# The exponential of a score unit in two pieces of 512 columns, each bank given back on its own

## What was changed

The one activation of 1024 columns becomes two of 512 columns, one per head. Each of the two P2 matmuls now signals by itself that its scores are there, and each exponential waits for its own half. P1, when it takes over a buffer from P2, waits ahead of its first matmul for the exponential of the first head only, and ahead of its second matmul for that of the second. The other waits on the two semaphores count twice as far, and P2 still waits once for the whole maximum.

```diff
             def ring(unit):
 
+                return wide[PLACE[unit] % 3]
+
+            def free_half(unit, e):
+
                 i = PLACE[unit]
                 if i >= 3:
                     kind, n = UNIT[i - 3]
-                    pe.wait_ge(s_exp if kind == "P2" else s_Sred, n + 1)
-                return wide[i % 3]
+                    if kind == "P2":
+                        pe.wait_ge(s_exp, 2 * n + e + 1)
+                    elif e == 0:
+                        pe.wait_ge(s_Sred, n + 1)
...
                 for e in range(2):
+                    free_half(("P1", n), e)
                     rows = slice(TILE * e, TILE * e + MROW)
...
                 for e in range(2):
+                    free_half(("P2", n), e)
                     rows = slice(TILE * e, TILE * e + ROWS)
-                    last = nc.tensor.matmul(dst[:, e * QC:(e + 1) * QC], kq[rows, g % 2, 1, kt // NQ, pr, kt % NQ * P:(kt % NQ + 1) * P],
-                                            kq[rows, g % 2, 0, qc, pr], start=True, stop=True)
-                last.then_inc(s_ST, 1)
+                    nc.tensor.matmul(dst[:, e * QC:(e + 1) * QC], kq[rows, g % 2, 1, kt // NQ, pr, kt % NQ * P:(kt % NQ + 1) * P],
+                                     kq[rows, g % 2, 0, qc, pr], start=True, stop=True).then_inc(s_ST, 1)
...
                 if half == 0:
-                    pe.wait_ge(s_exp, 2 * (step + 1))
+                    pe.wait_ge(s_exp, 4 * (step + 1))
...
                 if slot >= 0:
-                    act.wait_ge(s_ST, slot + 1)
                     step, pr = slot // 2, slot % 2
                     if pr == 0 and step >= 2:
 
                         act.wait_ge(s_pv, 2 * (step - 1))
-                    nc.scalar.activation(probs[:, step % 2, 2 * pr:2 * pr + 2, :], wide[PLACE["P2", slot] % 3][:, :].rearrange("p (e c) -> p e c", e=2),
-                                         ACT.Exp, scale=float(1.0 / np.sqrt(HD))).then_inc(s_exp, 1)
+                    for e in range(2):
+                        act.wait_ge(s_ST, 2 * slot + e + 1)
+                        nc.scalar.activation(probs[:, step % 2, 2 * pr + e, :], wide[PLACE["P2", slot] % 3][:, e * QC:(e + 1) * QC],
+                                             ACT.Exp, scale=float(1.0 / np.sqrt(HD))).then_inc(s_exp, 1)
```

More of the change, by code:

```diff
@@ L387, in _ @@
                         if g >= 2:
-                            sp.wait_ge(s_ST, SLOTS * (g - 1))
+                            sp.wait_ge(s_ST, 2 * SLOTS * (g - 1))
                         read_halves(sp, g, c)
```

## The computation

```python
scores = jnp.einsum('bhqd,bhkd->bhqk', q, k) / np.sqrt(HD)
attn = jax.nn.softmax(scores, axis=-1)
out = jnp.einsum('bhqk,bhkd->bhqd', attn, v)
x = layernorm(x + (out.transpose(0, 2, 1, 3).reshape(b, s, HID) @ wo.T + bo))
h = gelu(jnp.einsum('bsd,edh->ebsh', x, Wup) + bup)
y = jnp.einsum('ebsh,ehd->ebsd', h, Wdown) + bdown
x = layernorm(x + jnp.einsum('bse,ebsd->bsd', cw, y))
```

## Baseline

| | before |
|---|---|
| time, median of 3 (lowest to highest) | 2469.54 us (2462.46 to 2485.71) |
| profiled execution: its time, its span | 2467.15 us, 2465.4 us |
| busy over the span | PE 2288.5 us (93%), DVE 2054.1 (83%), ACT 1728.9 (70%) |
| 200 to 800 us of the span: busy | PE 599.46, DVE 525.35, ACT 453.32 of 600.00 us; granted TensorE clock 1.00 |
| 800 to 1430 us of the span: busy | PE 629.42, DVE 567.10, ACT 484.93 of 630.00 us; granted TensorE clock 1.00 |
| chain that ended last, by lines touched | L702 23%, L682 17%, L667 12%, L953 1% |
| exponential (L953), 128x1024 | 1024 of them, 1048.5 us, 1025 ns each |
| maximum (L1075), 128x1024 | 1024 of them, 1244.0 us, 1225 ns each |
| matmuls of P2 (L682), 512 columns | 2048 of them, 515.0 us, 499 ns each |

### Its profile

One profiled execution on the slowest core, in us unless ns is written; L12 is line 12 of the kernel. 1 busy time (PEld: TensorE's weight loads), 2 busy tenths in 40 slices (PEclk: granted clock), 3 DMA queues, 4 the chain that ended last, 5 costly groups with the idle time before them and its releaser, 6 DMA issues.

```text
span 2465.4 us, 51719 instructions
## 1 busy us (share of the span) xinstructions
PE 2288.5 (93%) x19228; PEld 1383.3 (56%) x19228; DVE 2054.1 (83%) x3106; ACT 1728.9 (70%) x2430; POOL 543.0 (22%) x499
## 2 busy tenths in 40 slices
PE   6899999999999999999999997844999999999992
PEld 3333333333443333333333333734999999999992
DVE  7889889889879889889889972754889898898995
ACT  2377777777767777777777786314888788888871
POOL 1120120122110120110110024573222222222222
PEclk8699999999999999999999999666999999999996
DMA  7041130130130130230221000245455544555325
GB/s 220 5 104 32 31 97 14 40 108 27 42 96 3 40 99 1 57 83 2 70 70 44 28 2 5 103 147 186 125 127 168 146 122 125 156 126 161 54 50 151
DMA packets 123880, 201.23 MB, mean 82 GB/s; under 512 B 20048, under 2 KB 79952, under 8 KB 117584
## 3 DMA queue, kind: packets, MB, share of 16 engines
q1 hardware_dynamic: 100944, 168.80, 23.4%
q0 software_dynamic: 21888, 28.72, 6.1%
q10 hardware_dynamic: 896, 1.57, 0.3%
HBM read 191.46 MB, written 74.42 MB: 108 GB/s over the span
## 4 chain that ended last, share of the span: by engine, by line
PE 87%; DVE 4%; POOL 3%; issue 2%; ACT 2%; DMA 1%; ACTq 0%; SPq 0%; POOLq 0%; DVEq 0%
PE bank L702 23%; PE wide L682 17%; PE bank L838 14%; PE wide L857 14%; PE wide L667 12%; POOL slots L609 3%; PE bank L731 2%; DVE mpart L1075 2%; PE bank L745 1%; PE wide L823 1%; ACT probs L953 1%; PE bank L721 1%; DVE stat L1340 0%; DVE v_all L1328 0%; PE wide L771 0%
## 5 line engine op out<-in xcount | busy, mean ns | idle before, releaser
L1075 DVE TENSOR_REDUCE mpart<-wide 128x2 f32<-128x1024 f32 x1024 | 1244.0, 1225 | 169.0 <-PE wide L667 153.5
L953 ACT ACTIVATE probs<-wide 128x1024 f32<-128x1024 f32 x1024 | 1048.5, 1025 | 326.8 <-PE wide L682 320.8
L702 PE MATMUL bank<-probs,vw 128*20 128x256 f32 x8192 | 646.0, 387 | 4.0 <-ACT part L944 0.6
L682 PE MATMUL wide<-kq 50*128 50x512 f32 x2048 | 515.0, 499 | 0.8 <-DVE mpart L1075 0.8
L667 PE MATMUL wide<-kq 48*128 48x512 f32 x2048 | 471.1, 457 | 19.8 <-DVE mpart L1075 18.7
L682 PEld LDWEIGHTS wide<-kq 50*128 50x128 f32 x2048 | 191.4, 184 | 408.8 <-issue 258.1
L857 PE MATMUL wide<-x_r,w_r 128*128 128x256 f32 x2880 | 402.3, 286 | 6.4 <-DVE w_r L1232 4.9
L838 PE MATMUL bank<-w_r,h_r 128*128 128x256 f32 x2880 | 384.3, 283 | 1.1 <-DVE free L1280 1.1
L857 PEld LDWEIGHTS wide<-x_r,w_r 128*128 128x128 f32 x2880 | 369.8, 194 | 7.0 <-issue 5.1
L838 PEld LDWEIGHTS bank<-w_r,h_r 128*128 128x128 f32 x2880 | 362.6, 192 | 1.3 <-DVE free L1280 1.3
L1013 ACT ACTIVATE free<-wide,bup_sb 128x256 f32<-128x256 f32 x480 | 246.5, 514 | 132.2 <-PE wide L857 130.2
(11 more groups left out here) (155 smaller groups left out, 1294.4 us busy)
## 6 DMA issues: line engine op xcount, KB each, us to landing
v_all<-w_exp SPq DMA_DIRECT2D x120, 1024.0 KB
halves<-hl SPq DMA_DIRECT2D x64, 512.0 KB, 3.8
kq<-halves SPq DMA_DIRECT2D x120, 192.0 KB, 4.2
free<-slots SPq DMA_DIRECT2D x60, 264.0 KB, 3.1
bdn_sb<-b_exp SPq DMA_DIRECT2D x60, 128.0 KB, 2.1
swapped<-plain SPq DMA_DIRECT2D x56, 128.0 KB, 2.3
v_all<-x SPq DMA_DIRECT2D x4, 1024.0 KB, 10.8
acc<-free SPq DMA_DIRECT2D x4, 1024.0 KB, 4.8
```

The costliest lines, as they stand in the source:

```text
L682: last = nc.tensor.matmul(dst[:, e * QC:(e + 1) * QC], kq[rows, g % 2, 1, kt // NQ, pr, kt % NQ * P:(kt % NQ + 1) * P], kq[rows, g % 2, 0, ...
L702: last = nc.tensor.matmul(banks[6][32 * h:32 * h + VW, cols], vw[:, g % 2, kt, h, :], probs[:, step % 2, h, cols], start=(kt == 0 and half ...
L953: nc.scalar.activation(probs[:, step % 2, 2 * pr:2 * pr + 2, :], wide[PLACE["P2", slot] % 3][:, :].rearrange("p (e c) -> p e c", e=2), ACT ...
L1075: nc.vector.tensor_reduce(mpart[:, bn % 2, :, pr, t, kc], wide[PLACE["P1", n] % 3][:, :].rearrange("p (e c) -> p e c", e=2), X, ALU.max).t ...
```

## Timing with the edit

The kernel now needs 1.6% more time.

The changed kernel took 2512.36 us (median of 4 runs, 2505.9 to 2520.28) against 2477.62 us (median of 4 runs) of the kernel before in the same rounds. The ratio is 1.0163, with a 95% interval of 1.0127 to 1.0200: slower by 1.6%, some 40 us. The profiled execution took 2516.76 us, with a span of 2515.0 us.

A forecast was written before the change was run, and what follows sets the result against it. The prediction took never-idle TensorE to bound the attention, with at most 430 x 0.15 = 65 us of waiting for the exponential to win; more than half going, about 40 us, gave 2469.5 - 40 = 2430 us, between 2398 and 2485.

The forecast's parts named there:

- what the time hangs on: Attention: every second TensorE slot lasts 1.38 instead of 1.23 us, as P1's weight load waits about 0.15 us for the exponential.
- how often: Attention: the wait comes in about 430 slots over 1353 us, so 65 us is all the change can win.
- the two matmuls of a pair are staggered: P2 pair: the first matmul ends perhaps 0.1 us before the second, so the first exponential piece begins earlier.
- P1's second load is due as much later as its matmul is second: P1 pair: the second weight load is due perhaps 0.1 us after the first, so the second piece is early enough.
- what the second activation costs: ScalarE: two overlapping pieces end 0.47 + 0.59 = 1.06 us after the first begins, 0.03 us later than one activation.
- The strongest: P2 matmuls end together, pieces don't overlap: second bank 0.15 us later, 65 us added, 2535 us; slower by over 1%: 0.17.
- overlap and no stagger: Exponential pieces overlap but P2 matmuls end together: 430 x 0.03 = 13 us more; within 1%: 0.29.

## Afterwards

### Why the prediction was wrong

The prediction was 2430 us, a gain of 40 us; the kernel lost about 40 us (ratio 1.0163, interval 1.0127 to 1.0200). In what follows a slot is one round of TensorE in the attention: the scores of 128 keys (P2), scores for the row maxima of a later slot (P1), and a half of an earlier product with the values (PV). A step is two slots. The buffer of the scores has two banks, one for each head, which go back to P1 when the exponential has read them.

**The main cause.** In most steps of this kernel two slots last as long as a loop: from P2, the scores, to the end of their exponential, to the P1 matmuls that take over the buffer, to PV and the next P2. The change made the end of the exponential later. Two pieces of 512 columns end 1.085 us after the first begins, one of 1024 columns ended after 1.025 us; and the exponential of every second slot began 0.05 us later, because the change had also turned the order of two waits ahead of it. Two slots went from 2.612 to 2.722 us. P1 can't finish before the second bank is back, so the bank that came back earlier paid for next to none of it. In the profiled executions, slots 64 to 960 took 32.9 us more, all of it in the 306 of 448 steps that the loop sets. The rest of the measured loss is not taken apart: in that pair of executions 9.0 us more fell in the first 64 slots, where the granted clock stayed at its lower level for longer.

**Right: what the time hangs on. Too high: how often.** The prediction read from the trace that one of two slots lasts 1.38 instead of 1.23 us, since P1's weight load waits for the exponential. That holds: when both pieces were cut to 448 columns, leaving out 64 columns of each head, so that the second ended 0.98 us after the first began, with the waits in their old order, the kernel took 2441.93 us, 0.9893 of the time before (0.9856 to 0.9930). It is the end of the exponential that sets the time, and not the number of instructions or signals. The count of some 430 such slots is one of waits: the whole trace before has 435. But in slots 64 to 960 only 306 of 448 steps were set by the loop (under 2.70 us before, under 2.85 us after); in the others, most with further work of TensorE, the changed kernel lost nothing in sum. So the most to be won in these slots was nearer 306 x 0.15 = 46 us, an estimate, than 65 us. That 430 times the measured 0.11 us makes 47 us, close to the 40 us lost, is in part luck.

**The step that failed: the two matmuls of a pair are staggered.** The gain rested on the first P2 matmul ending perhaps 0.1 us before the second, so that the first piece would begin earlier. The trace after shows what there is: in the second slot of a step the first piece begins 0.538 us after its P2, waiting for the first matmul alone, and the exponential of before, which waited for both, began after 0.546 us. The signal of the first matmul alone wins 0.008 us, where 0.1 us was hoped for. The start records of the pair had pointed to it, 3 to 4 ns apart, and the prediction set them aside because ends are modelled. The Trainium skill, "TensorE: Matmul & The Clock Gate", Part 3: Packing small matmuls, says of matmuls on different rows of the array that they overlap, about 4 ns apart in their starts, and keep their order in start and end; the trace agrees on the starts, 3 to 4 ns; the ends are modelled.

**The step that failed with it: P1's second load is due as much later as its matmul is second.** P1's first matmul did stop waiting, as predicted; its load went 0.40 us before the second one's (801.79 and 802.19). But nothing behind it moved: PV comes behind both in TensorE's order, and from the last load to the next P2 it is 0.98 us with one matmul left to do, and 0.99 us with two, since the two run side by side. With the two banks given back together and all else as changed, the kernel took 2510.72 us, 1.0134 of before (1.0074 to 1.0194), like the changed kernel, and two slots 2.726 us against 2.722. Giving a bank back on its own was worth 0.004 us in two slots and nothing that the times show.

**A term of the wrong size: what the second activation costs.** The prediction took 0.47 us from start to start and 0.59 us for the last, 1.06 us, from a copy of 512 columns beside an exponential. Start to start measured 0.493 us and the last piece 0.592 us, 1.085 us: 0.06 us more than one activation of 1024 columns (1.025 us), not 0.03. With this delay alone (the waits put back in their old order) two slots last 2.666 us, and the kernel takes 2496.95 us, 1.0101 of before (1.0070 to 1.0132). The Trainium skill, "ScalarE: Activation LUTs", What ACT_TABLE_LOAD costs, gives 186 ns and 0.833 ns a column for one with immediate scale and bias, with 93 ns of overlap between neighbours; by that the second activation would cost 93 ns, an estimate. The trace has 60 ns, and the measurement decides.

**A term that was left out: the turned waits.** The diff wrote the wait for PV ahead of the wait for the scores, and the prediction passed over it. The records show that the wait written first is carried by the activation and the other becomes an instruction of its own ahead of it. Turned, that instruction waits for the scores, which come last, and the activation starts later: 0.598 us from P2 to the start instead of 0.538. With the two waits turned in the kernel before and nothing else, two slots went from 2.612 to 2.672 us, and slots 64 to 960 of the trace took 14.2 us more; the whole time moved less clearly, 1.0028 (0.9996 to 1.0059). The difference between the changed kernel and the one with the order put back, 1.0163 and 1.0101, points the same way, with intervals that overlap.

**The named ways to the other side.** The strongest was that the matmuls of a pair end together and the second bank comes back later. That is what happened, as far as the starts and the 0.008 us tell of the ends. But it had ScalarE run its two pieces without overlap, 0.15 us later; they overlap by 0.10 us (0.493 from start to start against 0.597 for the first), and the delay was 0.06 us, with 0.05 us of another source beside it. The prediction also named the case that came out in kind, overlap and no stagger, at 13 us more; it was taken for no change, as the delay had half its size and the turned waits no term.

### What to carry to other kernels

Before a release is split, look at what waits for the last part: a split helps only if the last part comes earlier, or if what needs only the first part is on the path by itself. Write the loop out in the trace's own durations, from a start to the same start again; here five terms gave two slots to 0.002 us, and a change of any of them could be priced at once. And read the waits of a diff as instructions: of two waits on one instruction, see which is carried by it and which stands ahead, and keep the one that comes last on the instruction itself; here the other order delayed ScalarE by 0.06 us each time.

### What the runs showed of the hardware that was not expected

A wait instruction of 17 ns whose condition comes last delays the activation behind it by 0.06 us (0.545 to 0.606 us from P2, in the kernel before with its waits turned).

TensorE's clock comes up for the attention at a varying time: it stayed at its lower level (1.2 of 2.4 GHz) from 42.4 to 107.2 us in the profiled execution before, with TensorE busy for 46.76 of these 64.80 us, and from 47.7 to 129.7 us in that after, with TensorE busy for 64.85 of these 82.00 us; then it stayed at the upper level to the end of the attention. In the other four profiled executions, of kernels that differ in the attention alone, it rose at 102.3 to 111.1 us. So the late rise of one execution is not shown to come from the change. The runs' times follow the clock: of 25 runs of the kernel before, the ten with a mean granted clock of 0.948 or more took 2460 to 2469 us, and the five with 0.938 or 0.939 took 2485 to 2488 us. At a mean clock of 0.948 and 0.950 the changed kernel took 2508.0 and 2505.9 us, where the nine runs of the kernel before at 0.948 to 0.950 took 2462 to 2469 us; so the loss of about 40 us is not the clock's.
